# A four-image vision tower on one core: one extra product ahead of every score unit of paired heads

**Profile.** How to read it: one execution, slowest core, us unless ns; L and a number is a source line. 1 busy time by engine, 2 the same in 40 slices (tenths; PEclk the granted TensorE clock), 3 DMA queues, 4 the chain that set the end, 5 groups by cost and what they waited for, 6 DMA issues and landing times.

```text
span 607.3 us, 9291 instructions
## 1 busy us (share of the span) xinstructions
PE 486.7 (80%) x3636; PEld 393.8 (65%) x3636; DVE 330.7 (54%) x666; ACT 230.9 (38%) x453; POOL 128.2 (21%) x216
## 2 busy tenths in 40 slices
PE   5376579988898988895659988662759999999996
PEld 3255355466446437574559878551759999999996
DVE  1633745633754772634343745646596656566564
ACT  1332134633553664565158476413322211211211
POOL 3531501111213421312051044213362000000000
PEclk9777555556656557775769989755799999999999
DMA  9243703131111110000010011011040000000000
GB/s 224 79 110 101 174 3 77 50 87 38 53 54 37 45 54 2 0 1 2 0 53 1 2 52 53 0 53 52 2 154 1 1 18 2 18 1 1 20 1 18
DMA packets 12620, 25.75 MB, mean 42 GB/s; under 512 B 2096, under 2 KB 8784, under 8 KB 12576
## 3 DMA queue, kind: packets, MB, share of 16 engines
q1 hardware_dynamic: 12576, 25.15, 15.0%
HBM read 19.73 MB, written 5.28 MB: 41 GB/s over the span
## 4 chain that ended last, share of the span: by engine, by line
PE 65%; DVE 20%; ACT 6%; issue 5%; POOL 3%; DMA 1%; DVEq 0%; SPq 0%; ACTq 0%; POOLq 0%
PE unit L540 15%; PE unit L542 14%; PE unit L541 14%; PE unit L664 6%; PE unit L636 4%; PE unit L594 3%; PE unit L653 3%; DVE st L1130 2%; ACT xn L875 2%; PE unit L567 2%; DVE ehl L1139 2%; DVE mx L1208 1%; DVE ehh L1138 1%; PE unit L744 1%; DVE X L1239 1%
## 5 line engine op out<-in xcount | busy, mean ns | idle before, releaser
L1208 DVE TENSOR_REDUCE mx<-unit 86x2 f32<-86x514 f32 x96 | 64.6, 688 | 39.8 <-PE unit L636 39.1
L1031 ACT ACTIVATE es<-unit,cst 128x258 f32<-128x258 f32 x72 | 30.3, 472 | 125.6 <-PE unit L542 125.6
L540 PE MATMUL unit<-XMh,We 128*128 128x258 f32 x256 | 72.6, 284 | 0.7 <-ACT es L1031 0.7
L541 PE MATMUL unit<-XMl,We 128*128 128x258 f32 x256 | 72.2, 282 | 0.0
L542 PE MATMUL unit<-XMh,We 128*128 128x258 f32 x256 | 72.1, 282 | 0.0
L959 ACT ACTIVATE P<-unit 86x516 f32<-86x516 f32 x96 | 54.9, 588 | 24.3 <-PE unit L653 24.0
L664 PE MATMUL unit<-P,Vt 86*32 86x128 f32 (+3 forms) x768 | 57.3, 391 | 0.3 <-ACT P L959 0.3
L1367 DVE SCALAR_TENSOR_TENSOR eg<-unit,cst,es 128x258 f32<-128x258 f32 x64 | 28.1, 481 | 50.5 <-PE unit L542 50.1
L636 PE MATMUL unit<-Kst,Qst 48*86 48x258 f32 x192 | 45.6, 485 | 11.7 <-DVE mx L1208 5.0
L653 PE MATMUL unit<-Qst,Kst 50*86 50x258 f32 x192 | 40.4, 418 | 13.2 <-DVE mx L1208 6.9
L540 PEld LDWEIGHTS unit<-XMh,We 128*128 128x128 f32 x256 | 48.4, 189 | 0.9 <-issue 0.9
(11 more groups left out here) (231 smaller groups left out, 1210.8 us busy)
## 6 DMA issues: line engine op xcount, KB each, us to landing
stage<-experts SPq DMA_DIRECT2D x9, 768.0 KB, 4.2
qk_scratch<-qh SPq DMA_DIRECT2D x16, 129.0 KB, 2.5
qk_scratch<-ql SPq DMA_DIRECT2D x16, 129.0 KB, 2.5
Qst<-qk_scratch SPq DMA_DIRECT2D x16, 129.0 KB, 2.6
Kst<-qk_scratch SPq DMA_DIRECT2D x16, 129.0 KB, 2.5
stage<-weights SPq DMA_DIRECT2D x3, 512.0 KB, 4.0
xps<-patches SPq DMA_DIRECT2D x4, 338.6 KB, 9.9
Qst<-qk_scratch SPq DMA_DIRECT2D x16, 64.5 KB, 2.6
```

The costliest lines, as they stand in the source:

```text
L540: pe.matmul(dst, lh, rh, start=first, stop=False)
L541: pe.matmul(dst, lh, rl, start=False, stop=False)
L1031: ins = act.activation(es[:, n % 2, m], UP_A[:, m, 0:TP], ACT.Silu, bias=cst[:, a:a + 1])
L1208: dve.tensor_reduce(mx[:, i % 2, n // 4, n % 4::4], u[0:TC, :, 0:T], AX, ALU.max).then_inc(v_free, 1)
```

**Timings so far.**

| | before |
|---|---|
| time, median of three runs | 603.64 us |
| time of the profiled execution | 609.07 us |
| its span | 607.3 us |
| TensorE matmuls, busy | 486.7 us, 80% of the span |
| VectorE, busy | 330.7 us, 54% |
| ScalarE, busy | 230.9 us, 38% |
| GpSimd, busy | 128.2 us, 21% |
| TensorE's part in the chain that ended last | 65% |

**Reference program.**

```python
q = (x @ wq.T).reshape(b, s, NH, HD).transpose(0, 2, 1, 3)
k = (x @ wk_a.T @ wk_b.T).reshape(b, s, NH, HD).transpose(0, 2, 1, 3)
v = (x @ wv_a.T @ wv_b.T).reshape(b, s, NH, HD).transpose(0, 2, 1, 3)
...
scores = jnp.einsum('bhqd,bhkd->bhqk', q, k) / np.float32(np.sqrt(HD))
attn = jax.nn.softmax(scores, axis=-1)
out = jnp.einsum('bhqk,bhkd->bhqd', attn, v)
```

**Modification.** Ahead of the two score products of each `p1` and `p2` unit, from half image 1 on, stands one product of 258 columns with a stationary block of 128 by 128. It multiplies the high part of the output weights with itself, and writes the columns that the first product of the pair then overwrites. Its result is read by nobody. These are 2 x 7 x 12 = 168 products. TensorE waits once for the high part of those weights.

```diff
+        def keep_busy(u, n):
+
+            for k in range(n):
+                pe.matmul(u[:, k % 2, 0:TP], Woh[:, 0:128], Woh[:, 0:TP], start=True, stop=True)
+
...
-                u = unit(step)
+                if i == 1 and n == 0:
+                    pe.wait_ge(w_hi, 2)
+                u = unit(step)
+                if i >= 1:
+                    keep_busy(u, 1)
                 for j in range(2):
                     heads = slice(64 * j, 64 * j + 3 * HD)
                     ins = pe.matmul(u[0:TC, j, 0:TP], Qst[i % NS][heads, n % 4, tok(n // 4)],
...
                 u = unit(step)
+                if i >= 1:
+                    keep_busy(u, 1)
                 for j in range(2):
                     t, pair, heads = n % 6 // 2, 2 * (n // 6) + n % 2, slice(64 * j, 64 * j + 3 * HD + 2)
                     ins = pe.matmul(u[0:TC, j, 0:TP], Kst[i % NS][heads, pair, tok(t)], Qst[i % NS][heads, pair, :],
```

**After the run.** Slower: a run takes 9.9% more time than it did.

With the change the kernel takes 662.76 us (median of four runs, 660.93 to 664.48) where the kernel before took 602.94 us beside it. The ratio is 1.0991, with an interval from 1.0945 to 1.1038: about 60 us slower.

What follows compares the result with a forecast made beforehand. TensorE at a low clock was taken as the bound. Fast rounds 12 us less, slow ones 6 us more, already fast ones 3 us more, other stages' wide products 10 us less: about 12 us gain, 592 us, between 566 and 620.

Steps and rivals of the forecast that it cites:

- the price of one extra product: Two products added to each of 84 rounds in TensorE's queue: 0.42 us a round at low clock, 0.22 us at high.
- The second step that failed: Score rounds after wide products: the raised clock no longer falls; 45 of some 60 slow rounds become fast, 12 us less.
- I had forecast 0.98 us: A score round at the high clock with two extra products: 0.76 + 0.22 = 0.98 us in place of 1.24 us.
- TensorE set the pace: TensorE bounds the kernel where the change acts: from 100 to 120 us busy for all 20.00 us at clock 0.50.
- VectorE and ScalarE had room: From 100 to 120 us VectorE is busy 14.19 us, ScalarE 11.53 us; VectorE's 0.88 us just fits a 0.98 us round.
- The rival that I named: Extra products don't hold the clock; 60 slow rounds grow 0.42 us each, kernel about 629 us; chance of slower 0.28.

**Why the prediction was wrong.**

I forecast 592 us within 566 to 620 us, and the kernel took 662.76 us, slower than the worst case that I named.

The main cause is the price of one extra product. The prediction put it as "0.42 us a round at the low clock, and by an estimate 0.22 us at the high one" for two products, from the 0.21 us at which wide products follow each other. At the low clock a round of score and pv steps grew by 1.25 us, from 1.24 to 2.49 us, which is 0.63 us for each product, three times the forecast. The 0.21 us is the pace within a stream of products of one shape. The extra product contracts over 128 rows and stands beside score pairs that lie in two 64-row halves, so the shape changes on the way in and on the way out. Cut down to eight columns of weights and eight streamed columns, it still added 0.22 us a unit and made the kernel 2.9% slower. The 128 columns of weights, which did not load under the product before, added 0.20 us and brought it to 5.9%. The streamed columns, the only part that I had counted, added the last 0.21 us and brought it to 9.9%.

The trace of the kernel before had such a price in it, in the very run of nine wide products from which I took the pace:

```profile
176.70 0.51 PE L540 MATMUL unit<-W0h,lath 128*86 128x256 f32 x1
177.01 0.41 PE L541 MATMUL unit<-W0l,lath 128*86 128x256 f32 x1
...
178.50 0.41 PE L542 MATMUL unit<-W0h,latl 128*86 128x256 f32 x1
178.85 0.51 PE L636 MATMUL unit<-Kst,Qst 48*86 48x258 f32 x2
```

The first of the nine was 0.31 us ahead of the second (176.70 to 177.01), and the score pair came 0.35 us behind the last (178.50 to 178.85). I read only the 0.21 us between.

Three runs show that the shape and not the amount of work decides. With two products of 64 rows, one in each half, in place of each one of 128 rows, as many rows and columns were streamed and the shape was the scores' own: a unit grew by 0.25 us, and the kernel took 622.71 us. With the same columns over 64 rows alone it was also 0.25 us, and 626.09 us. With as many full-width products, but two behind one turn, a round at the low clock took 1.97 us in place of 2.49 us, and the kernel 626.87 us. That the score pair overwrites the product's columns is no cause: with other columns written the kernel took 664.76 us. The Trainium skill, in TensorEngine Tiling (Array Packing), Key Properties, states that a change of the tiling mode drains the engine. The trace agrees in so far as each change of shape costs time, 0.22 us a unit for the product of eight by eight columns; the draining itself is in no record.

The second step that failed is that the clock, once raised, "no longer falls in the rounds that follow". It fell. From 100 to 120 and from 180 to 200 us the granted clock was 0.50 with TensorE busy for all 20.00 us, and over the whole of the softmax attention it was 0.62, as it was before. Extra products can hold it: with four ahead of each unit it was 1.00 in both of these windows, and with two ahead of each p1 unit it was 1.00 from 100 to 120 us and 0.50 from 160 to 180 us. One ahead of each unit was not enough in this kernel.

But the second step was not what decided. After wide products the changed kernel had rounds at the high clock, and they took 1.45 us, more than the 1.24 us of the kernel before at the low clock; I had forecast 0.98 us. With four products ahead of each unit and the clock held, the kernel took 661.06 us, no better than with one. So a held clock alone would not have brought the score rounds of the change under what they took before.

Two things were right: TensorE set the pace, and VectorE and ScalarE had room. The page shows the consequence: TensorE's busy time rose by 72.8 us, 17.4 us of it went into its former idle time, and 55.4 us lengthened the span. The rival that I named, slow rounds without a held clock at 629 us, was the right case with the wrong price in it. It is close to the 626.09 us of the product over 64 rows, which cost 0.25 us, near the 0.21 us that I had put in.

What stays open: which of the score rounds keep a clock that is up and which lose it was only seen, not explained; and what the price of a turn is made of was not measured. The 0.22 us hold the load of the eight columns (0.09 us), their streaming and the change of shape together. One product ahead of each p1 unit alone was not run. The changed kernel has such rounds before its p2 units get their product: at the high clock one took 1.08 us (97.98 to 99.06 us), less than the 1.24 us of the kernel before, and after the clock had fallen one took 1.75 us (100.44 to 102.19 us). Whether the clock could be held that way is not shown.

**What to carry to other kernels.**

A product put in between is not priced by the pace of a stream of its like: take from the trace the distance of starts across each change of shape, in and out (here 0.31 and 0.35 us at the low clock where the pace was 0.21 us), and see whether its weights load under the product before. Filler for TensorE should have the shape of its neighbours, and two fillers behind one turn are cheaper than one behind each of two. Where work of different shapes alternates, grouping it saves turns, but the gain can go into waits for the other engines: in the kernel before, with its ring of three buffers, pv steps in groups behind three score units gave 0.6%, and pairs behind four gave nothing.

**What the runs showed of the hardware.**

A full-array product of eight by eight columns among score pairs in 64-row halves costs 0.22 us in the mean at the low clock: 0.10 us behind a pv step, where the shape changed in any case, and 0.34 us between two score pairs. A streamed product of 258 columns costs 0.21 us. Weight loads that ran under no other product took 0.09 us for 8 columns, 0.22 us for 86 and 0.29 us for 128. A product over 64 rows with 128 columns of weights loaded them while other products ran, and cost 0.25 us.

A fully busy TensorE stood at 0.50 for 20 us at a stretch, in the kernel before as in the changed one. I had not expected that three more products ahead of each unit would cost nothing: 661.06 us with four, 662.76 us with one, with the clock from 100 to 120 us at 1.00 and at 0.50.
